# WKV attention and int8 FFN on one core: part of the WKV numerator moved from VectorE to ScalarE and GpSimd, the last channel tile in two halves, and four changes of order behind it

**Trace summary.** How to read it: one execution, slowest core, us unless ns; L and a number is a source line. 1 busy time by engine, 2 the same in 40 slices (tenths; PEclk the granted TensorE clock), 3 DMA queues, 4 the chain that set the end, 5 groups by cost and what they waited for, 6 DMA issues and landing times.

```text
span 1201.2 us, 18223 instructions
## 1 busy us (share of the span) xinstructions
PE 1085.3 (90%) x5415; PEld 594.4 (49%) x5415; DVE 931.5 (78%) x1189; ACT 628.2 (52%) x944; POOL 402.3 (33%) x357
## 2 busy tenths in 40 slices
PE   3777777766779999999999999998999999999998
PEld 2766666656555444444444444433444444444443
DVE  6999999999878667564646464898888788878883
ACT  5788888886678433333333333354454445444530
POOL 2655556554401232423222332601321122112311
PEclk9888888998789999999999999999999999999999
DMA  7343535433118999898899889995877777777752
GB/s 280 141 166 116 210 144 205 169 121 131 70 44 225 282 302 336 257 287 236 278 261 279 274 248 288 276 305 199 291 243 249 257 284 248 258 249 283 254 192 105
DMA packets 196099, 271.54 MB, mean 226 GB/s; under 512 B 82992, under 2 KB 148576, under 8 KB 194272
## 3 DMA queue, kind: packets, MB, share of 16 engines
q1 hardware_dynamic: 196064, 271.12, 68.5%
HBM read 151.54 MB, written 100.66 MB: 210 GB/s over the span
## 4 chain that ended last, share of the span: by engine, by line
PE 69%; DVE 11%; issue 9%; ACT 5%; POOL 3%; DMA 2%; SPq 1%; ACTq 0%; DVEq 0%; POOLq 0%
PE psum L1542 28%; PE psum L1573 27%; DVE arena L947 4%; PE psum L1586 4%; PE psum L1492 4%; DVE arena L952 3%; PE psum L1418 2%; PE psum L1441 1%; DMA arena<-arena 1%; ACT arena L751 1%; ACT arena L744 1%; POOL arena L587 1%; POOL arena L582 1%; PE psum L1501 1%; PE psum L1445 1%
## 5 line engine op out<-in xcount | busy, mean ns | idle before, releaser
L1542 PE MATMUL psum<-arena 128*128 128x512 bf16 x1776 | 383.6, 379 | 0.0
L1573 PE MATMUL psum<-arena 128*128 128x512 f16 x1520 | 332.5, 380 | 4.6 <-ACT arena L908 4.6
L1542 PEld LDWEIGHTS psum<-arena 128*128 128x128 bf16 x1776 | 173.8, 98 | 209.3
L870 ACT ACTIVATE arena<-psum,cols,sc 128x1024 f32<-128x1024 f32 x111 | 133.7, 1204 | 252.3 <-PE psum L1542 246.5
L1573 PEld LDWEIGHTS psum<-arena 128*128 128x128 f16 x1520 | 149.0, 98 | 185.5 <-ACT arena L908 5.1
L1204 DVE TENSOR_REDUCE hmax<-arena 128x1024 f32 (+1 forms) x111 | 134.5, 1218 | 135.8 <-ACT arena L870 135.4
L891 ACT ACTIVATE arena<-arena,one 128x1024 f32<-128x1024 f32 x125 | 152.7, 1237 | 85.5 <-DMA arena<-h_spill 82.9
L676 POOL TENSOR_TENSOR arena<-arena 128x1024 f32<-128x1024 f32 x32 | 83.7, 2624 | 301.4 <-DMA arena<-x_spill 280.5
L947 DVE TENSOR_TENSOR_SCAN arena<-dec,psum 128x511 f32<-128x511 f32 x128 | 148.3, 1200 | 0.3 <-issue 0.3
L1286 DVE TENSOR_SCALAR arena<-arena 128x1024 f16<-128x1024 f32 x128 | 115.8, 909 | 41.7 <-ACT arena L891 41.6
L1418 PE MATMUL psum<-identf,arena 128*128 128x128 f32 x505 | 82.1, 316 | 48.6 <-DVE arena L952 27.7
(11 more groups left out here) (150 smaller groups left out, 1184.2 us busy)
## 6 DMA issues: line engine op xcount, KB each, us to landing
arena<-h_spill SPq DMA_DIRECT2D x128, 512.0 KB, 4.5
h_spill<-arena SPq DMA_DIRECT2D x112, 512.0 KB, 4.4
arena<-in_L_ffn_w_dram SPq DMA_DIRECT2D x36, 512.0 KB, 4.8
arena<-in_ctx_dram SPq DMA_DIRECT2D x16, 1024.0 KB, 11.2
x_spill<-arena SPq DMA_DIRECT2D x8, 2048.0 KB, 6.6
arena<-x_spill SPq DMA_DIRECT2D x32, 512.0 KB, 5.5
out_dram<-arena SPq DMA_DIRECT2D x32, 512.0 KB, 2.8
arena<-in_x_dram SPq DMA_DIRECT2D x7, 2048.0 KB, 8.0
```

The costliest lines, as they stand in the source:

```text
L870: nc.scalar.activation(HST[slot].rearrange("p (a s) -> p a s", a=2), psum[:, 2 * (slot % 2):2 * (slot % 2) + 2, :], ACT.Gelu, scale=sc1[:, ...
L1542: last = nc.tensor.matmul(bank(2 * (slot % 2) + h), W1S[jj][:, c, :], xqT(2 * tg_ + h)[:, c, :], start=(c == 0), stop=(c == NC - 1))
L1573: last = nc.tensor.matmul(bank(k), lhs[:, i, :], rhs[:, i, :], start=(i == 0 and not onto), stop=(i == KH - 1), skip_group_check=onto)
```

**Old kernel.**

| | before |
|---|---|
| median of 3 runs | 1203.16 us (1201.75 to 1206.14) |
| profiled execution | 1203.02 us, span 1201.2 us |
| TensorE busy | 1085.3 us (90% of the span) |
| VectorE busy | 931.5 us (78%) |
| ScalarE busy | 628.2 us (52%) |
| GpSimd busy | 402.3 us (33%) |
| WKV scans (line 947) | 128 of 1200 ns |

**Computes.**

```python
# x, ctx: (8, 512, 1024) float32; w1 (4096, 1024), w2 (1024, 4096)
x = x + tanh(g_xattn) * wkv(time_decay, time_first, layernorm(x), ctx)
x = x + tanh(g_ffn)   * ffn(layernorm(x))

def wkv(time_decay, u, k, v):          # w = -exp(time_decay); per batch and channel, over the tokens
    # a running numerator aa and denominator bb, both decayed by exp(w) at each token
    y_t = (aa + exp(u + k_t) * v_t) / (bb + exp(u + k_t))
    aa, bb = exp(w) * aa + exp(k_t) * v_t, exp(w) * bb + exp(k_t)

def ffn(h):                            # both layers: int8 with one scale for x, one for each row of w
    return quant_linear(gelu(quant_linear(h, w1, b1)), w2, b2)
```

**Patch.**

1. In channel tiles 0, 2, 5 and 7 of each batch (all but tile 7 of the last batch) the term exp(u)·exp(k)v of the numerator is computed by ScalarE from PSUM into a new tile `NUM`, and GpSimd adds the scan's state to it. VectorE's combined operation then covers the denominator alone. The states are double-buffered, and the denominator is scanned first.
2. The row means of a batch go from VectorE to GpSimd (sums) and ScalarE (scaling), except in the last batch.
3. The last channel tile of the last batch goes in two halves of 256 tokens through scan, combination, reciprocal, division, product, output and row means. The transposes of the first w1 tiles stand ahead of the halves' products on TensorE, and their rounding on GpSimd is done at tiles 2 to 5 in place of 4 to 7.
4. The unused products ahead of the first layer are 46 in place of 30. The fourth transpose of block 0 stands ahead of the first half of the first product.
5. At the start of the second layer the rounding of four parts of block 1 stands ahead of one combination of block 0, and a copy (`copy_u2`) stands one place earlier.

```diff
+        BY_POOL = (0, 2, 5, 7)
-        X2_MAX = {4: (0,), 5: (1,), 7: (2, 3)}
+        X2_MAX = {4: (0,), 6: (1,), 7: (2, 3)}
-        WARM_X = 30
+        WARM_X = 46
...
                # GpSimd
+                def add_state(b, s):
+                    pool.wait_ge(scans, 3 * (NC * b + s) + 3)
+                    pool.wait_ge(num_act, split_before(b, s) + 1)
+                    ge(pool, y_T, NC * b + s - 1)
+                    nc.gpsimd.tensor_tensor(ND[s % 2][:, 0, :], NUM, STATE[s % 2][:, 0, :], ALU.add
+                                            ).then_inc(num_pool, 1)
+                def x2_mean(b):
+                    pool.wait_ge(x2_ready, X2_PER * (b + 1))
+                    link(nc.gpsimd.tensor_tensor(acc[:, :, 0:2], acc[:, :, 0:2], acc[:, :, 2:4], ALU.add))
+                    nc.gpsimd.tensor_tensor(x2s[:, :], acc[:, :, 0], acc[:, :, 1], ALU.add).then_inc(sum_ready, 1)
...
                     for s in range(NC):
+                        if by_pool(s, last):
+                            add_state(b, s)
                         if s < 2:
                             ekv(b, gen, par, 1, (2 * s, 2 * s + 1))
+                        if s == 3 and not first:
+                            x2_mean(b - 1)
...
-                        divide(NC * b + s, s)
-                        if last and s >= CH:
-                            i = s - CH
+                        if last and s == NC - 1:
+                            divide_halves()
+                        else:
+                            divide(b, NC * b + s, s)
+                        if last and 2 <= s < 2 + G0:
+                            i = s - 2
...
                # ScalarE
+                def scale_num(b, s):
+                    n = NC * b + s
+                    act.wait_ge(kv_T, n + 1)
+                    ge(act, num_pool, split_before(b, s))
+                    nc.scalar.activation(NUM, bank(2 * (s % 2)), ACT.Identity, scale=eu[:, s:s + 1]
+                                         ).then_inc(num_act, 1)
...
                     for s in range(NC):
-                        reciprocal(NC * b + s, s)
+                        if s < NC - 1:
+                            if by_pool(s + 1, last):
+                                scale_num(b, s + 1)
+                        elif not last and 0 in BY_POOL:
+                            scale_num(b + 1, 0)
+                        if last and s == NC - 1:
+                            y_out(b, 2)
+                            reciprocal_halves()
+                        else:
+                            reciprocal(NC * b + s, s)
...
                # VectorE
+                    if s in BY_POOL:
+                        nc.vector.tensor_copy(state[:, 1, 0:1], kv[:, 1, 0:1])
+                        scan_one(state, kv, s, 1)
+                        dve.wait_ge(num_act, split_before(b, s) + 1)
+                        nc.vector.tensor_copy(state[:, 0, 0:1], kv[:, 0, 0:1]).then_inc(scans, 1)
+                        scan_one(state, kv, s, 0)
...
-                    nc.vector.scalar_tensor_tensor(out=ND[s % 2], in0=kv, scalar=eu[:, s:s + 1],
-                                                   in1=STATE[:, :, 0:T], op0=ALU.mult, op1=ALU.add
+                    nc.vector.scalar_tensor_tensor(out=ND[s % 2][:, part, :], in0=kv[:, part, :], scalar=eu[:, s:s + 1],
+                                                   in1=state[:, part, :], op0=ALU.mult, op1=ALU.add
                                                    ).then_inc(nd_ready, 1)
...
                # VectorE, last tile
+                    for h in range(2):
+                        at, end = max(1, h * HT), (h + 1) * HT
+                        for a in range(2):
+                            nc.vector.tensor_tensor_scan(
+                                out=state[:, a, at:end], data0=dec[:, s:s + 1].to_broadcast([P, end - at]),
+                                data1=kv[:, a, at - 1:end - 1], initial=state[:, a, at - 1:at] if h else 0.0,
+                                op0=ALU.mult, op1=ALU.add).then_inc(scan_half, 1)
+                        dve.wait_ge(scan_half, 2 * h + 2)
+                        nc.vector.scalar_tensor_tensor(out=ND[s % 2][:, :, h * HT:end], in0=kv[:, :, h * HT:end],
+                                                       scalar=eu[:, s:s + 1], in1=state[:, :, h * HT:end],
+                                                       op0=ALU.mult, op1=ALU.add).then_inc((nd_half, nd_ready)[h], 1)
...
                 evict_w1a(0)
                 evict_w1a(1)
-                x2_mean(LAST)
+                last_mean(0)
                 evict_w1a(2)
                 evict_w1a(3)
-                for t in range(NT):
+                last_max(0)
+                last_mean(1)
+                for t in range(1, NT):
+                    last_max(t)
...
                # TensorE
+                w1a_transpose(0)
+                w1a_transpose(1)
+                y_half(0, half_ready, 1, half_T)
+                pe.wait_ge(nd_ready, NC * NB)
+                w1a_transpose(2)
+                w1a_transpose(3)
+                y_half(1, y_ready, NC * NB, y_T)
...
-                for t in range(3):
+                for t in range(NT):
                     xq_transpose(0, t)
                 first_half(0)
-                xq_transpose(0, 3)
...
                # VectorE, start of the second layer
                     dve.wait_ge(hs_ready, 4)
+                    for q8 in range(4):
+                        round_h(1, q8, 1)
```

More of the change, by code:

```diff
@@ L112, in flamingo_wkv_ffn @@
         EK = [words(8192 + i * 2048, 2048).rearrange("p (t c) -> p t c", t=NT) for i in range(2)]
[L113 to L116 removed]
+        STATE = [words(at, n).rearrange("p (a s) -> p a s", a=2)[:, :, 0:T] for at, n in ((12800, 1024), (12288, 2048))]
+        ND = [words(13824 + i * 1024, 1024).rearrange("p (a s) -> p a s", a=2) for i in range(2)]
+        NUM = words(15872, T)
+        TGI = sb("tgi", [P, P], F32)[:, :]
         SQ = [words(E_W + i * D, D) for i in range(2)]
@@ L230, in flamingo_wkv_ffn @@
         nm2_ready, tgi_ok = sem("nm2_ready"), sem("tgi_ok")
+        scan_half, nd_half, recip_half, half_ready, half_T = (
+            sem(n) for n in ("scan_half", "nd_half", "recip_half", "half_ready", "half_T"))
+        num_act, num_pool, sum_ready = sem("num_act"), sem("num_pool"), sem("sum_ready")
         kv_T, scans, nd_ready, recip, y_ready, y_T, x2_ready = (
@@ L265, in flamingo_wkv_ffn, with by_pool, split_before @@
         LAST = NB - 1
+        BY_POOL = (0, 2, 5, 7)
+        HT = T // 2
+        def by_pool(s, last):
+            return s in BY_POOL and not (last and s == NC - 1)
+        def split_before(n_batch, s):
+            return len(BY_POOL) * n_batch + sum(k < s for k in BY_POOL)
         EKV_DVE = tuple(range(NT))
@@ L582, in ekv, with divide, divide_halves, batch @@
                         nc.gpsimd.tensor_tensor(v, v, EK[hf][:, t, :], ALU.mult).then_inc(ekv_ready, 1)
-                def divide(n, s):
+                def divide(b, n, s):
                     pool.wait_ge(recip, n + 1)
+                    if s in BY_POOL:
+                        pool.wait_ge(num_pool, split_before(b, s) + 1)
                     nd = ND[s % 2]
                     nc.gpsimd.tensor_tensor(nd[:, 0, :], nd[:, 0, :], nd[:, 1, :], ALU.mult).then_inc(y_ready, 1)
-                def batch(b, gen, gen_next, par, last):
+                def divide_halves():
+                    for h, (after, count, done) in enumerate(((recip_half, 1, half_ready), (recip, NC * NB, y_ready))):
+                        pool.wait_ge(after, count)
+                        nd = ND[(NC - 1) % 2][:, :, h * HT:(h + 1) * HT]
+                        nc.gpsimd.tensor_tensor(nd[:, 0, :], nd[:, 0, :], nd[:, 1, :], ALU.mult).then_inc(done, 1)
+                def batch(b, gen, gen_next, par, first, last):
                     for s in range(NC):
+                        if by_pool(s, last):
+                            add_state(b, s)
                         if s < 2:
                             ekv(b, gen, par, 1, (2 * s, 2 * s + 1))
+                        if s == 3 and not first:
+                            x2_mean(b - 1)
                         if s == 3 and not last:
@@ L727, in exp_k, with y_tiles, x2_mean @@
                                              scale=rstd[:, c:c + 1], bias=kb[:, c:c + 1]).then_inc(ek_ready, 1)
+                def y_tiles(b, p, tiles):
+                    for t in tiles:
+                        nc.scalar.activation(x_at(b)[:, t, p * PW:(p + 1) * PW], y_at(t, p), ACT.Identity,
+                                             accum_out=acc[:, t, p:p + 1]).then_inc(x2_ready, 1)
                 def y_out(b, p):
                     act.wait_ge(y_T, NC * b + 2 * p + 2)
-                    ge(act, nm2_ready, b)
+                    ge(act, sum_ready, b)
                     apart()
-                    for t in range(NT):
```

(91 more changed lines are left out.)

46 lines of the change are left out of this document (31 added, 15 removed).

**Forecast.** VectorE was taken to set the WKV stage's pace, with ScalarE nearly full after the change. Savings of 13 (WKV stage) + 2.5 (tail) + 3 (join) + 0.5 (second layer) = 19 us gave 1184 us, 8 times in 10 between 1177 and 1192.

**After the run.** Change in run time: -1.2%.

| | before | changed | changed, on another chip |
|---|---|---|---|
| median | 1202.99 us (1201.75 to 1206.14, 4 runs) | 1188.84 us (1183.79 to 1189.79, 4 runs) | 1185.81 us (1184.93 to 1189.31, 5 runs), before 1201.94 there |
| ratio to before, 95% interval | | 0.9875 [0.9858, 0.9891] | 0.9869 [0.9849, 0.9889] |
| profiled execution, span | 1203.02, 1201.2 us | 1183.79, 1182.0 us | 1185.81, 1184.0 us |
| VectorE, ScalarE, GpSimd busy | 931.5, 628.2, 402.3 us | 902.0, 644.0, 444.0 us | |

The change makes the kernel about 1.3% faster, 14 us in the first comparison and 16 in the second. The first profiled execution is the fastest of its four, so its difference from the profile of before (19.2 us) is larger than that of the medians.

A forecast was written before the change was run, and what follows sets the result against it.

The forecast's parts named there:

- VectorE sets the pace: WKV stage: VectorE, busy 29.2 of 30 us, loses about 2.5 us a batch and could run it in 34.4.
- The short combination: WKV stage, VectorE: a combined operation of 1284 ns falls to about 670 ns, estimated from its size.
- The row means: WKV stage: the row means leave VectorE, 0.5 us with their wait.
- The extra copies: WKV stage, VectorE: an extra copy costs about 0.1 us.
- ScalarE would be nearly full: WKV stage: ScalarE goes from some 32 to 34.6 us a batch; a batch takes 35.2 us, about 13 us gained.
- How ScalarE's fullness would show: WKV stage: ScalarE, working in order, will wait now and then for a transpose; no size given.
- The rival: WKV stage: ScalarE's scaling waits ahead of the reciprocal, each batch 1 us longer, about 1210 us; slower given 0.03.
- The tail: End of the WKV stage: halves overlap reciprocal, division, product and output, about 2.5 us saved.
- The join: After the last maxima: more unused products and the earlier transpose together save 3 us.
- The part put down to the clock: Join: sixteen more unused products close most of TensorE's 3.85 us idle gap, giving back about 2 us.
- The earlier transpose: Join: lets the second half of the product start about 1 us sooner.
- The second layer: Start of the second layer: its new order is worth about 0.5 us.

**Why the prediction was right in direction and 5 us too low, point by point.**

**The main cause.** The kernel became 14 to 16 us faster (ratio 0.9875 [0.9858, 0.9891] and 0.9869 [0.9849, 0.9889]), most of it because the numerator's term left VectorE in 31 of 64 channel tiles. In those the combination takes 729 in place of 1284 ns. With the term put back on VectorE and all else as changed, the WKV stage was 10.6 us longer (last tile's first scan at 309.84 in place of 299.26 us) and the kernel took 1195.14 us where the kernel before took 1201.04. Another 3.2 us of the stage do not come from the split. By the traces about 3.0 of them are the row means that left VectorE: 0.3 us in each of six batches and 1.2 us in the last.

**VectorE sets the pace, and loses 2.5 us a batch.** Right: in six batches its busy time fell from 216.09 to 201.87 us, 2.4 us a batch. The terms in it were off and cancelled in part, which is luck. The short combination was put at 670 ns and took 729, because 174 ns of the instruction do not depend on its size: 0.24 us a batch less than forecast. The row means were put at 0.5 us and their removal shortened a batch by 0.3. The extra copies were put at about 0.1 us each, but with the split VectorE's busy time fell by 0.53 us for each split tile (214.63 to 201.87 us for 24 of them), so that next to nothing of the 0.555 us was lost to them. The batch before was put at 36.9 us and took 37.0 on average, 35.8 once and 37.3 five times.

**ScalarE would be nearly full, and a batch take 35.2 us, 13 us over the stage.** Right: ScalarE was busy 34.0 us a batch (forecast 34.6), a batch took 35.4, the stage gained 13.8. Its new operation took 686 ns, not the 582 of the copy that it was sized by. 14.2 us of work left VectorE in six batches and 9.8 us came through; VectorE's idle time rose by 4.5 us. Cutting ScalarE's new operation to a quarter of the tokens, with VectorE's work nearly unchanged, shortened six batches by 3.1 us, brought the kernel to 1180.91 us and took 2.5 of these 4.5 us away. Whether by ScalarE's load or by the wait for this one operation was not parted, and what holds the rest was not tested. The Trainium skill, "Perfetto Trace Analysis", section "Optimizing Scalar/DVE Operations", says that with a saturated VectorE moving work to ScalarE or GpSimd may pay; the traces agree: the first two tiles of a batch gave 7.2 us over the stage by one trace of a kernel with two split tiles and 5.3 by another, the next two 3.4 and 5.2. That the returns fall shows a little in six batches (4.6 and 3.9 us, then 3.3 and 3.5) and is not shown for the whole stage.

**How ScalarE's fullness would show.** Partly wrong. The prediction had ScalarE wait for a transpose. The waits stand elsewhere, most of them at the turn of a batch: VectorE waits for ScalarE's squares (2.3 us in six batches) and for TensorE's product of tile 6 (2.8 us), which is late behind transposes that wait for GpSimd; ScalarE waits for GpSimd, which must have read the single buffer of the scaled numerator. The addition of x ahead of that product took 1.89 us at a granted clock of 1.00 and 3.62 us at 0.50. The rival, a batch 1 us longer for the scaling that stands ahead of the reciprocal, did not come about: batches are 1.6 us shorter.

**The tail, 2.5 us.** Right to 0.1 us: from the last tile's first scan to the last maximum it takes 15.1 us in place of 17.6, and 17.4 with the halves undone.

**The join, 3 us.** Right within 1 us, and not a fixed amount. The join (from the last maximum to the second half product) took 16.74 us before, 14.76 us in a kernel with the old join (30 unused products, the fourth transpose behind the first half product), 14.39 us in one trace with the new one and 13.50 to 13.53 in five others. TensorE was idle 3.8 us before its transposes with 30 unused products and 1.3 us with 46. In the stretches in which the transposes and the first half product ran, the granted clock was 0.72 and 0.59 before (2.4 GHz in part, the lower level of 1.2 GHz in the rest), 0.87 and 0.79 in the other kernel with the old join, 0.66 and then 1.00 in one trace of the changed kernel, and 1.00 throughout in the other, where the half product took 3.66 us in place of 6.17. The part put down to the clock, forecast at 2 us, was thus 2.0 or 2.5 us against the trace of before, but only 0.0 or 0.5 against the other kernel with the old join, which lost less. The earlier transpose, forecast at 1 us, gave 0.35 us where the clock was low and 0.7 us at the full clock: without the half product itself, the way from the first transposes to the second half product was 5.10 us before, 4.75 in one trace and 4.38 in the other.

**The second layer, 0.5 us.** This step failed. The new order removed TensorE's one wait of 4.6 us, but other waits took its place: together they were 6.7 us before, and 5.8 and 8.7 us in two traces of the changed kernel. From the second half product to the end it was 853.8 us before and 853.2 and 856.0 after; in six traces of kernels with the new order it was 854.4 us on average, and in two with the old one 854.2.

**The sum, 19 us, 1184 us.** The range (1177 to 1192) held the measured 1188.84. The first profiled execution gives the sum almost exactly (19.2 us), but it was the fastest of nine; the second gives 17.2 us, and the medians 14.2 and 16.1. What can be shown of that difference is that the second trace is 2.8 us longer in the two layers and 0.9 us shorter in the join. Where the executions of 1188 to 1190 us lose theirs stays open, since none of them was traced. The WKV stage ended at 299.26 and 299.36 us in the two traces, but with two split tiles it ended at 302.67 and 304.58, so it is not ruled out.

**What to carry to other kernels.**

When one engine is at 97% and the next at 87%, count what a shift of work leaves on each before counting what it takes from the first: here 14.2 us of work left VectorE in six batches and 9.8 us came through. One trace of each kernel would have said that the second pair of shifted tiles gives half of the first; a second trace made the two pairs equal, so a difference of 2 us between stages needs more than one execution. Size a halved operation by its fixed part as well (1284 to 729 ns, not to 642), and the new one by its own source and destination (686 ns, not 582). A reordering that removes one long wait has to be judged by the sum of waits in its neighbourhood, over more than one execution.

**What was not expected of the hardware.**

From the third batch to the seventh, a batch of the kernel before took 37.26 to 37.28 us every time, although TensorE's granted clock went from 0.86 to 0.95 and its busy time from 28.1 to 25.4 us between them. The changed kernel takes 34.7 to 35.9 us in the same batches, though VectorE is busy 33.9 to 34.1 us in each. With VectorE at 97% of the time nothing behind it showed; with VectorE at 95 and ScalarE at 96%, TensorE's eight small products in 1.89 or 3.62 us stand in the chain for which VectorE waits. That these account for the spread is likely but was not tested, and with two split tiles, where ScalarE is busy 93% of the time, the batches also spread, from 35.7 to 36.5 us. And the same idle time of 3.84 to 3.85 us before the transposes was followed by a half product of 6.17 us in one trace and 4.12 us in another.
